# Rows of B and C by DMA from DRAM, and the scan's drive on GpSimd, in a kernel of four chained blocks

**Trace summary.** How to read it: one execution, slowest core, us unless ns; L and a number is a source line. 1 busy time by engine, 2 the same in 40 slices (tenths; PEclk the granted TensorE clock), 3 DMA queues, 4 the chain that set the end, 5 groups by cost and what they waited for, 6 DMA issues and landing times. The chain is left out here.

```text
span 5869.2 us, 65117 instructions
## 1 busy us (share of the span) xinstructions
PE 4248.6 (72%) x18192; PEld 2047.7 (35%) x18192; DVE 3972.2 (68%) x6552; ACT 2260.2 (39%) x3269; POOL 1690.2 (29%) x1275
## 2 busy tenths in 40 slices
PE   2577777777777777777777777777777776777877
PEld 0233324333243433324333243332434333243332
DVE  5576676767767576775766767677675767757655
ACT  2234434243443434433344342434424344332423
POOL 5342331323323142330423313233231423303200
PEclk9888778797887988888787897878979888887988
DMA  2110111101111101111101111011111111111011
GB/s 66 36 31 21 44 39 44 38 12 44 44 40 39 33 28 37 44 38 39 44 12 44 41 42 38 12 44 44 42 37 31 29 38 44 38 39 44 8 44 44
DMA packets 117068, 216.77 MB, mean 37 GB/s; under 512 B 15600, under 2 KB 87216, under 8 KB 104128
## 3 DMA queue, kind: packets, MB, share of 16 engines
q1 hardware_dynamic: 116672, 212.02, 12.9%
HBM read 118.11 MB, written 58.72 MB: 30 GB/s over the span
## 5 line engine op out<-in xcount | busy, mean ns | idle before, releaser
L1114 DVE TENSOR_REDUCE mx<-ps_u 128x2 f32<-128x1024 f32 (+3 forms) x1024 | 1004.9, 1017 | 305.9 <-PE ps_u L578 150.9
L836 ACT ACTIVATE wide<-ps_u 128x1024 f32<-128x1024 f32 (+3 forms) x1024 | 851.0, 863 | 595.1 <-PE ps_u L597 322.9
L1394 POOL TENSOR_TENSOR cs<-state,c_row 128x512 f32<-128x512 f32 x480 | 755.9, 1575 | 985.0 <-ACT c_row L767 811.6
L575 PE MATMUL ps_u<-qkT 96*128 96x512 bf16 (+3 forms) x2048 | 720.7, 436 | 306.8 <-DMA qkT<-scratch 234.6
L1007 DVE TENSOR_TENSOR_SCAN state<-decay,drive 128x512 f32<-128x512 f32 x512 | 673.0, 1345 | 133.9 <-POOL cs L1394 110.5
L1398 POOL TENSOR_TENSOR acc<-acc,cs 128x512 f32<-128x512 f32 x480 | 700.8, 1460 | 70.2 <-POOL cs L1394 64.4
L597 PE MATMUL ps_u<-qkT 99*128 99x512 bf16 (+3 forms) x2048 | 642.5, 395 | 89.1 <-DMA qkT<-m_rows 72.8
L618 PE MATMUL ps_o<-wide,v_strip 128*32 128x512 f32 (+3 forms) x4096 | 506.6, 570 | 20.8 <-ACT wide L836 10.5
L1373 POOL TENSOR_SCALAR ve<-mv 128x4 f32<-128x4 f32 x80 | 18.8, 235 | 1648.3 <-DVE mv L1018 1648.3
L575 PEld LDWEIGHTS ps_u<-qkT 96*128 96x128 bf16 x2048 | 208.4, 114 | 707.0 <-issue 299.3
L546 PE MATMUL ps_b<-bc_parts,pick 96*128 96x512 bf16 x512 | 230.2, 450 | 253.7 <-DVE drive L995 194.9
(11 more groups left out here) (197 smaller groups left out, 6534.5 us busy)
## 6 DMA issues: line engine op xcount, KB each, us to landing
qkT<-scratch SPq DMA_DIRECT2D x384, 256.0 KB, 5.0
scratch<-wide SPq DMA_DIRECT2D x128, 384.0 KB, 4.6
fT<-pv SPq DMA_DIRECT2D x128, 128.0 KB, 2.8
zt<-pv SPq DMA_DIRECT2D x128, 128.0 KB, 2.8
x_tok<-in_x SPq DMA_DIRECT2D x16, 512.0 KB, 3.6
out<-base SPq DMA_DIRECT2D x16, 512.0 KB, 3.0
qkT<-m_rows SPq DMA_DIRECT2D x384, 4.0 KB
w_exp<-in_w_exp SPq DMA_DIRECT2D x1, 2048.0 KB
```

What stands on the lines that cost most here:

```text
L575: mm = pe.matmul(bank[:, j, 0:n], qT[0:KQK, h, qt * P:(qt + 1) * P], kT[0:KQK, h, 0:n], start=True, stop=bool(l))
L836: act.activation(prob[i % 2][:, u, :, 0:n], bank[:, :, 0:n], ACT.Exp, scale=QK_SCALE).then_inc(g.evac["main", "act"], 1)
L1114: dve.tensor_reduce(mx[:, qt, h:h + 2], bank[:, :, 0:n], AX.X, ALU.max).then_inc(g.evac["main", "dve"], 1)
L1394: pool.tensor_tensor(dst, state[half][:], c_row[n % 2][:], ALU.mult).then_inc(state_used, 1)
```

**Starting point.**

| What | Value |
|---|---|
| time, median of 3 runs (lowest, highest) | 5859.38 us (5856.24, 5863.28) |
| the profiled execution: own time, span | 5870.97 us, 5869.2 us |
| mean granted TensorE clock | 0.837 |
| PE busy | 4248.6 us, 72% |
| DVE busy | 3972.2 us, 68% |
| ACT busy | 2260.2 us, 39% |
| POOL busy | 1690.2 us, 29% |
| DVE drive from PSUM (L995) | 512 of 678 ns, 326.3 us |
| PE row products (L546) | 512 of 450 ns, 230.2 us |
| ACT copies of C rows (L767) | 256 of 599 ns, 153.4 us |
| POOL products (L1394), sums (L1398) | 480 of 1575 ns, 480 of 1460 ns |
| DMA moved | 216.77 MB, 37 GB/s |

**Reference program.**

```python
dbc = einsum('bld,ed->ble', h, W_dbc)            # h = softplus(layernorm(x))
delta, B, C = split(dbc, [64, 80], axis=-1)       # 64 + 16 + 16 columns
delta = softplus(einsum('blr,dr->bld', delta, W_dt) + b_dt)
dA  = exp(delta[..., None] * A)                   # decay, for each n of 16
dBx = (delta * h)[..., None] * B[:, :, None, :]   # drive
hs  = associative_scan(a2*a1, a2*b1 + b2)(dA, dBx)  # along the tokens
y   = einsum('bldn,bln->bld', hs, C) + h * Dp
```

**Patch.** The scan's 32 rows (16 of B, 16 of C) are copied from PSUM to SBUF in float32, stored to DRAM, and each is loaded back spread over 128 partitions, into two buffers for B and two for C. TensorE's picking products, the split of the rows into three bfloat16 parts, and ScalarE's copies of C go away. The drive of step n + 1 is computed by GpSimd at the start of its work on step n. The loads stand in the queue of SyncE between the attention's own transfers, whose loop is written out for it.

```diff
-        bc_parts = sb("bc_parts", [3 * 2 * NS, L], BF16)
-        bc_rest = sb("bc_rest", [2 * 2 * NS, L])
+        bc = sb("bc", [2 * NS, L])
+        bc_dram = nc.dram_tensor("bc_rows", (2 * NS, L), F32).ap()
         decay_t, drive_t = sb("decay", [P, KD, L]), sb("drive", [P, KD, L])
         decay = [decay_t[:, k, :] for k in range(KD)]
         drive = [drive_t[:, k, :] for k in range(KD)]
         state = [sb(f"state{k}", [P, L]) for k in range(2)]
+        b_row = [sb(f"b_row{k}", [P, L]) for k in range(2)]
         c_row = [sb(f"c_row{k}", [P, L]) for k in range(2)]
...
+            def store_rows(seq):
+                b.wait_evac(sp, seq, "dbc0")
+                sp.dma_start(bc_dram, bc[:]).then_inc(rows_stored, 16)
+                sp.wait_ge(rows_stored, seq * 16 + 16)
+            def load_b(seq, n):
+                if n >= 2:
+                    sp.wait_ge(drive_ready, seq * KD * NS + KD * (n - 1))
+                sp.dma_start(b_row[n % 2][:], bc_dram[n].partition_broadcast(P)).then_inc(b_loaded[n % 2], 16)
+            def load_c(seq, n):
+                if n >= 2:
+                    sp.wait_ge(state_used, seq * KD * NS + KD * (n - 1))
+                sp.dma_start(c_row[n % 2][:], bc_dram[NS + n].partition_broadcast(P)).then_inc(c_loaded[n % 2], 16)
...
+                ssm = seq + 1
+                def rows(b_rows, c_rows):
+                    if not isinstance(seq, int) or seq < NSEQ - 1:
+                        for n in b_rows:
+                            load_b(ssm, n)
+                        for n in c_rows:
+                            load_c(ssm, n)
+                if not isinstance(seq, int) or seq < NSEQ - 1:
+                    store_rows(ssm)
+                rows((0, 1), (0, 1))
+                for half in range(KD):
+                    exchange(at[0], half)
+                move_m(seq, 0, 0)
+                move_m(seq, 0, 1)
+                if not isinstance(seq, int) or seq:
+                    store_y(seq - 1, done)
+                rows((2,), ())
+                move_pv(seq, 0, 0)
+                rows((3,), (2,))
+                move_m(seq, 0, 2)
+                rows((4,), (3,))
+                move_pv(seq, 0, 1)
+                rows((5,), (4,))
+                move_m(seq, 0, 3)
+                rows((6,), (5,))
+                move_pv(seq, 0, 2)
+                rows((7,), (6,))
+                rows((8,), (7,))
+                move_pv(seq, 0, 3)
+                rows((9,), (8, 9))
+                exchange(at[1], 0)
+                rows((10,), (10,))
+                exchange(at[1], 1)
+                rows((11,), ())
+                move_m(seq, 1, 0)
+                rows((), (11,))
+                move_m(seq, 1, 1)
+                rows((12,), ())
+                move_pv(seq, 1, 0)
+                rows((13,), (12,))
+                move_m(seq, 1, 2)
+                rows((14,), (13,))
+                move_pv(seq, 1, 1)
+                rows((15,), (14,))
+                move_m(seq, 1, 3)
+                rows((), (15,))
+                move_pv(seq, 1, 2)
+                move_pv(seq, 1, 3)
                 if more:
                     sp.wait_ge(x_used, used)
                     load_x(seq + 2)
+            store_rows(0)
+            for n in range(NS):
+                load_b(0, n)
+                load_c(0, n)
...
-            def ssm_row(seq, n, name):
-
-                bank = b.wait_free(pe, seq, f"{name}{n}")
-                pe.wait_ge(bc_ready, seq + 1)
-                row = n if name == "b" else NS + n
-                pe.matmul(bank[:], pick[:, row:row + 1].to_broadcast([3 * 2 * NS, P]), bc_parts[:],
-                          start=True, stop=True).then_inc(b.filled["main"], 1)
...
-            def ssm_c_row(seq, n):
-                bank = b.wait_filled(act, seq, f"c{n}")
-                wait_past(act, state_used, seq * KD * NS + KD * max(n - 1, 0))
-                act.activation(c_row[n % 2][:], bank[:], ACT.Copy).then_inc(b.evac["main", "act"], 1)
...
                 dve.tensor_copy(dr[:], bank[0:R, :]).then_inc(dr_ready, 1)
-                rows = bank[R:R + 2 * NS, :]
-                n2 = 2 * NS
-                sstep(dve.tensor_copy(bc_parts[0:n2, :], rows))
-                sstep.wait()
-                dve.tensor_tensor(bc_rest[n2:2 * n2, :], rows, bc_parts[0:n2, :], ALU.subtract).then_inc(b.evac["main", "dve"], 1)
+                wait_past(dve, rows_stored, seq * 16)
+                dve.tensor_copy(bc[:], bank[R:R + 2 * NS, :]).then_inc(b.evac["main", "dve"], 1)
             def ssm_z(seq):
-                n2 = 2 * NS
-                b.wait_evac(dve, seq, "dbc0")
-                sstep(dve.tensor_copy(bc_parts[n2:2 * n2, :], bc_rest[n2:2 * n2, :]))
-                sstep.wait()
-                dve.tensor_tensor(bc_parts[2 * n2:3 * n2, :], bc_rest[n2:2 * n2, :], bc_parts[n2:2 * n2, :],
-                                  ALU.subtract).then_inc(bc_ready, 1)
                 for half in range(KD):
                     bank = b.wait_filled(dve, seq, f"dt{half}")
                     dve.tensor_scalar(zt[:, half, :], bank[:], vec[:, V_BDT, half:half + 1], None, ALU.add).then_inc(b.evac["main", "dve"], 1)
                 dve.wait_ge(e_ready, seq * 2 + 2)
                 dve.scalar_tensor_tensor(dT, zt[:], 0.0, et, ALU.max, ALU.add).then_inc(h_ready, 1)
                 dve.wait_ge(h_ready, seq * 2 + 2)
-                sstep(dve.tensor_tensor(dx[:], dT, hT[:], ALU.mult))
-                sstep.wait()
-
-            def ssm_drive(seq, n):
-                bank = b.wait_filled(dve, seq, f"b{n}")
-                for half in range(KD):
-                    k = n * KD + half
-                    wait_past(dve, state_ready, seq * KD * NS + max(k - 1, 0))
-                    ins = dve.tensor_tensor(drive[half], dx[:, half, :], bank[:], ALU.mult)
-                    ins.then_inc(b.evac["main", "dve"] if half == KD - 1 else drive_ready, 1)
+                dve.tensor_tensor(dx[:], dT, hT[:], ALU.mult).then_inc(dx_ready, 1)
             def ssm_scan(seq, n):
                 for half in range(KD):
                     k = n * KD + half
                     dve.wait_ge(decay_ready, seq * 2 * NS + k + 1)
-                    if half == 0:
-                        dve.wait_ge(drive_ready, seq * NS + n + 1)
-                    else:
-                        b.wait_evac(dve, seq, f"b{n}")
+                    dve.wait_ge(drive_ready, seq * KD * NS + k + 1)
                     wait_past(dve, state_used, seq * KD * NS + max(k - 1, 0))
                     dve.tensor_tensor_scan(state[half][:], decay[half], drive[half], 0.0,
                                            ALU.mult, ALU.add).then_inc(state_ready, 1)
...
+            def ssm_drive(seq, n, half):
+                if half == 0:
+                    pool.wait_ge(b_loaded[n % 2], seq * (NS // 2 * 16) + (n // 2 + 1) * 16)
+                pool.tensor_tensor(drive[half], dx[:, half, :], b_row[n % 2][:], ALU.mult).then_inc(drive_ready, 1)
+            def ssm_open(seq):
+                pool.wait_ge(dx_ready, seq + 1)
+                for half in range(KD):
+                    ssm_drive(seq, 0, half)
             def ssm_step(seq, n):
-                b.wait_evac(pool, seq, f"c{n}")
                 for half in range(KD):
                     k = n * KD + half
                     pool.wait_ge(state_ready, seq * KD * NS + k + 1)
+                    if n + 1 < NS:
+                        ssm_drive(seq, n + 1, half)
+                    if half == 0:
+                        pool.wait_ge(c_loaded[n % 2], seq * (NS // 2 * 16) + (n // 2 + 1) * 16)
                     if n == 0:
                         wait_past(pool, b.filled["main"], seq * len(b.uses))
...
+                        if l == 0:
+                            ssm_open(ssm)
                         for n in range(SCANS[l]):
```

More of the change, by code:

```diff
@@ L50 @@
 ROUND = 12582912.0
-N_DVE_STEP, N_DVE_SSM, N_DVE_MLP = 110, 17, 19
+N_DVE_STEP, N_DVE_SSM, N_DVE_MLP = 110, 14, 19
 LN_PER_SEQ = 5
@@ L179, in build @@
         mask_kq = sb("mask_kq", [P, P], BF16)
-        pick = sb("pick", [3 * 2 * NS, 2 * NS], BF16)
         neghalf = sb("neghalf", [P, T])
@@ L277, in build @@
         z_ready, e_ready, h_ready = sem("z_ready"), sem("e_ready"), sem("h_ready")
-        dr_ready, bc_ready = sem("dr_ready"), sem("bc_ready")
+        dr_ready = sem("dr_ready")
         decay_ready, drive_ready = sem("decay_ready"), sem("drive_ready")
+        rows_stored, dx_ready = sem("rows_stored"), sem("dx_ready")
+        b_loaded, c_loaded = [[sem(f"{n}_loaded{k}") for k in range(2)] for n in "bc"]
         state_ready, state_used = sem("state_ready"), sem("state_used")
@@ L344, in build @@
         b = Banks({(7,): ps_b[:]}, lin("xT", KD, "dve", [(7,)]) + lin("dbc", 1, "dve", [(7,)]) + lin("dt", KD, "dve", [(7,)])
-                  + sum([lin("b", 1, "dve", [(7,)], n) + lin("c", 1, "act", [(7,)], n) for n in range(NS)], [])
```

(38 more changed lines are left out.)

**Effect.** Run time went up by 5.0%.

The change makes the kernel slower: 6153.95 us, the median of four runs (6149.45 to 6157.23), against 5857.81 us (5851.94 to 5863.28), a ratio of 1.0501 with a 95% interval of 1.0484 to 1.0517. The forecast of 6050 us had the direction, but the time lies above its range of 5960 to 6130.

The account below looks back on a forecast made before the run. GpSimd was taken to bound the kernel where the change acts. Ten us for each of 15 sequences, 150, plus 43 for the first scan, added to 5859 gave 6052 us; predicted 6050, between 5960 and 6130.

Parts of the forecast that it names:

- the rows' way through DRAM: Loads of B and C rows in the scan: said to have a step's time to land, counted as nothing.
- What bounds: GpSimd was said to hold the first scan; in the second attention VectorE waits 5.0 us for outputs, TensorE 6.3 behind it.
- The price of a half: GpSimd's work for half a scan step, where saturated: 4.8 us instead of 3.5, so 9.6 us a step.
- The first scan: First sequence's scan, which nothing overlaps: 32 halves by 1.3 us, adding about 43 us once.
- The first attention: Later sequences' scans there: seven of eight steps at 9.6 us end 8 later, 5.9 of it slack; about +5 us.
- The second attention: Later sequences' scans there: six steps take 55 us instead of 46, ahead of VectorE's and TensorE's wait; +8 us.
- The returns: Shorter scan starts, without copies of C rows and splitting of B and C: about 3 us back.
- The sum: Whole kernel: +10 us for each of 15 sequences, 150, and 43 before; 5859 + 193 = 6052 us.
- The way to the faster side: VectorE and TensorE pace the attentions' steps, drives' 1.3 us saved for five pairs each: about 5710 us; faster 0.10.

**Why the forecast had the direction and missed the size.**

**The main cause.** The change makes GpSimd's work for each half of a step three operations instead of two, and a half takes 4.70 us instead of 3.48 where GpSimd works without a gap. A step of 9.4 us is longer than the 7.5 us at which the first attention had issued steps, so the scans wait for GpSimd, and the first attention's division and the end of the second attention wait behind the scans. With the drives cut to one column and all else as changed, loads included, the kernel took 5808 us instead of 6154; with the sums left out and the drives in full, 5720, against 5870 for the kernel before on the same chip. So the work of GpSimd costs the time, and the rows' way through DRAM does not account for it. The first attention's steps say the same. The seven behind the first took 52.3 us before the change and 52.6 with one-column drives, where GpSimd by itself needs 7.2 us a step; they took 60.5 us with the drives of one half of the features put back on VectorE, where it needs 8.6, and 66.5 after the change, where it needs 9.4.

**What bounds.** The forecast had GpSimd hold the first scan and the tail of the second attention, and that was right: at that tail VectorE still waits 5.0 us for the last sum, and TensorE 8.4 us behind it, where it waited 6.3.

**The price of a half.** Estimated at 4.8 us, measured 4.70. The scans and GpSimd's two-input operations take turns: a scan that is issued at 111.64 beside a sum that ends at 112.84 lasts until 113.93, 2.29 us in all, where the shortest scan of the kernel takes 1.19, and the drive issued at 112.80 lasts 2.18 us instead of 1.26. The Trainium skill, page "SBUF — State Buffer", section "Who interferes with whom", says that a VectorE instruction with two SBUF inputs contends with a GpSimd instruction that reads SBUF, and that the port pair that the two engines share is an exclusive lock. The trace agrees: a one-column product on GpSimd took 1.11 us beside a scan and 0.18 at the least.

**The first scan.** Forecast +43 us, measured +34. A half grew by 1.22 us and not by 1.3, the last step has no next drive to compute, and GpSimd's work behind the first state began 2.4 us earlier (77.96 instead of 80.34).

**The first attention: the step that failed.** It was put at +5 us a sequence, with 3 more to come back from an earlier start; measured was +9.9 with that return in it, 148 us over the kernel. The sum set seven steps at 9.6 us, 67 us, against a stretch of 60 us that holds eight, and so had GpSimd end 8 us later. The time of the seven was right (66.5 us on the mean of 15 sequences), but the seven had taken only 52.3 before: seven against seven, the same price gives 15 us, and 14.2 were measured. Then 5.9 us of GpSimd's idle time ahead of the next normalisation were counted as slack, with a guess that VectorE would take some of it back. Only 2.6 us of it were given up on the mean, because that normalisation does not wait for GpSimd's last sum: it comes 11.0 us behind the end of VectorE's last scan before the change, and 11.1 after it. The division stands behind that scan, the scan waits for GpSimd, and it ended 9.8 us later. TensorE's wait for the division, 276 us over the kernel instead of 76, does not measure this: it was 198 us with the one-column drives, whose first attentions were 1.5 us shorter than before.

**The second attention.** Forecast +8 us, measured +6.5 a sequence. Here the same six steps were compared: they were to take 55 us and took 54 in the second sequence's scan, 46 before. On the mean of 15 sequences they took 54.9 instead of 48.7, so the sequence from which the forecast was worked out had had shorter ones than the rest.

**The returns.** Three us a sequence were to come back from shorter starts, and 2.2 did: GpSimd's first work behind a state in the first attention begins 67.8 us after the normalisation ahead of it instead of 70.0. They are hidden in the +9.9 of the first attention; what shortened the start was not separated. The MLPs and the experts together differ by about 0.1 us.

**The sum.** 34 + 148 + 98 and about nothing elsewhere is the 280 us by which the profiled spans differ (the medians differ by 296), where 43 + 75 + 120 - 45 = 193 was forecast. With the return, the first attention was put at 30 us and cost 148, and this is more than the whole miss: the first scan and the second attention were put 9 and 22 us too high, and so by luck the forecast came out closer than its first attention.

**The way to the faster side.** It was to come true if VectorE and TensorE paced the steps after all. They do not: VectorE lost 180 us of work and TensorE 54, and both only waited longer. Where GpSimd has two operations a half, though, the kernel gets faster: without the sums it is 2.5% faster than before, most of it in the second attention (7.8 us a sequence). That isn't all relief of VectorE and TensorE, as without the last sums VectorE's wait for the outputs is 77 us shorter too.

**Open.** The granted TensorE clock (the mean over a stretch) was lower in the attentions after the change, 0.78 against 0.82 in the first and 0.73 against 0.81 in the second attention of the third sequence; TensorE was busy 93.0 of 147 us in the first, where it had been busy 93.1 of 134. What part of the attentions' loss comes through the clock was not separated, though the kernel with one-column drives had 0.76 in the second attention, which was shorter than before. Nor was it tried to place the division ahead of the last scans.

**What to carry to other kernels.**

An engine that is busy 29% of the time, and 39% with the added work, can still be the one that sets the pace: compare its time for one step with the interval at which steps are issued, and count the same steps on both sides. Here work moved one step ahead stayed hidden in the first attention while a step took GpSimd less than the interval (7.2 us against 7.5); at 8.6 and 9.4 us each step added about the difference, and an engine that works in program order passed it on. Idle time of an engine is slack only for what waits for that engine's end. And where an operand lies is part of an operation's price: a row moved from PSUM to SBUF can double the product that reads it (677 to 1335 ns here, beside a busy GpSimd).

**What the runs showed of the hardware that was not expected.**

- The drive on VectorE takes 677 ns with one operand in PSUM and 1335 ns on average with both in SBUF, beside the same products and sums on GpSimd. Beside an idle GpSimd the SBUF form is as fast, 1.28 us for a pair; beside a busy one a pair took 3.36. So the undoing of one half of the change, the drives on VectorE but the rows by DMA, stayed at 6027 us, and reading the B row from PSUM brought it to 5915. By the Trainium skill, page "SBUF — State Buffer", section "Who interferes with whom", a VectorE instruction with at most one SBUF input, outside certain modes, does not contend with GpSimd; the 677 ns agree.
- It costs the other side too: GpSimd's product took 1841 ns with VectorE's drives reading SBUF and 1715 with their B row in PSUM (1575 in the kernel before).
